# Overflow spans of the count aggregates as three bf16 products each, without the cast of their blocks to fp32

### What is the reference?

```python
def gcn_conv(x, src, dst, W, b, n):
    h = x @ W                                   # 256 -> 128, then 128 -> 64
    loop = jnp.arange(n, dtype=src.dtype)
    s = jnp.concatenate([src, loop])
    d = jnp.concatenate([dst, loop])
    deg = jax.ops.segment_sum(jnp.ones(s.shape, h.dtype), d, num_segments=n)
    dinv = jnp.where(deg > 0, jax.lax.rsqrt(jnp.maximum(deg, 1.0)), 0.0)
    norm = dinv[s] * dinv[d]
    msg = h[s] * norm[:, None]
    out = jax.ops.segment_sum(msg, d, num_segments=n)
    return out + b
...
x = jax.nn.relu(batch_norm(gcn_conv(x, src, dst, W1, b1, n), g1, be1))
x = jax.nn.relu(batch_norm(gcn_conv(x, src, dst, W2, b2, n), g2, be2))
```

### What was edited?

An overflow block is multiplied as it was loaded, in bf16, with the three bf16 parts of its source tile one after the other into the same bank, in place of one fp32 product with the fp32 values. The fp32 copy and its semaphore go; the ring of overflow groups has 3 buffers in place of 2, and ScalarE loads a group when the last products on its buffer are done.

```diff
@@ -1395,17 +1395,16 @@
 
     nc = c.nc
     stage = Stage()
-    R, RO, A = 3, 4, 2
+    R, RO, A = 3, 4, 3
     groups = OVERFLOW // LOAD
     sb = lambda n, shape, dt=F32: s.enter_context(nc.sbuf_tensor(f"{tag}_{n}", shape, dt))
     blocks, more = sb("blocks", [P, R, T, 128], BF16), sb("more", [P, A, LOAD, 128], BF16)
-    more_f = sb("more_f", [P, A, LOAD, 128])
     from_at, to_at = offsets
     wide = PARTS * width
     ps = [c.banks[4 + b][:, 0:wide] for b in range(2)]
     ps_o = [c.banks[b][:, 0:width] for b in range(RO)]
-    used, chain, taken, cast, summed, added = (
-        c.semaphore(f"{tag}_{n}") for n in ("used", "chain", "taken", "cast", "summed", "added"))
+    used, chain, taken, summed, added = (
+        c.semaphore(f"{tag}_{n}") for n in ("used", "chain", "taken", "summed", "added"))
     arrived, more_in = ([c.semaphore(f"{tag}_{n}{b}") for b in range(r)] for n, r in (("arrived", R), ("more_in", A)))
     PER_TILE = -(-OVERFLOW // T)
     EVERY = T // PER_TILE
@@ -1427,18 +1426,12 @@
 
         for g in range(A):
             load_more(g)
-        casts = [max(0, g * LOAD // PER_TILE - 1) for g in range(groups)]
+        loads = [(g - A + 1) * LOAD // PER_TILE for g in range(groups)]
         for t in range(T):
-            for g in range(groups):
-                if casts[g] != t:
-                    continue
-                act.wait_ge(more_in[g % A], 16 * (g // A + 1))
-                if g >= A:
+            for g in range(A, groups):
+                if loads[g] == t:
                     act.wait_ge(summed, (g - A + 1) * LOAD)
-                nc.scalar.copy(more_f[:, g % A, :, :], more[:, g % A, :, :]).then_inc(cast, 1)
-                if g + A < groups:
-                    act.wait_ge(cast, g + 1)
-                    load_more(g + A)
+                    load_more(g)
             if aside is not None:
                 aside.scalar_tile(act, t)
         if aside is not None:
@@ -1475,11 +1468,13 @@
             g, k = divmod(o, LOAD)
             source = pe.value_load(from_at[0:1, o:o + 1], min_val=0, max_val=(T - 1) * width)
             if k == 0:
-                pe.wait_ge(cast, g + 1)
+                pe.wait_ge(more_in[g % A], 16 * (g // A + 1))
             if o >= RO:
                 pe.wait_ge(added, o - RO + 1)
-            nc.tensor.matmul(ps_o[o % RO], more_f[:, g % A, k, :], flat_of(values[:, :, :])[:, ds(source, width)],
-                             start=True, stop=True).then_inc(summed, 1)
+            for j in range(PARTS):
+                mm = nc.tensor.matmul(ps_o[o % RO], more[:, g % A, k, :], split[:, ds(source * PARTS + j * width, width)],
+                                      start=(j == 0), stop=(j == PARTS - 1))
+            mm.then_inc(summed, 1)
 
         for t in range(T):
             left = list(slots_of(t))
```

### What did one profiled run look like?

How to read it: one execution, slowest core, us unless ns; L and a number is a source line. 1 busy time by engine, 2 the same in 40 slices (tenths; PEclk the granted TensorE clock), 3 DMA queues, 4 the chain that set the end, 5 groups by cost and what they waited for, 6 DMA issues and landing times. The chain is left out here.

```text
span 2511.7 us, 39228 instructions
## 1 busy us (share of the span) xinstructions
PE 1673.6 (67%) x9409; PEld 1292.4 (51%) x9410; DVE 1227.2 (49%) x2801; ACT 731.8 (29%) x1766; POOL 640.9 (26%) x665
## 2 busy tenths in 40 slices
PE   0354367777777741299999990268882488963997
PEld 0233245555555541188888880145551366622996
DVE  8999777667676543111111112553347322255335
ACT  3344144444444320023232230121101111112443
POOL 0242257777777614400000006300002000010000
PEclk9965589889888755599999995559995688955998
DMA  5100035555555601445455442213320233201000
GB/s 196 56 21 21 19 106 157 151 155 155 157 153 162 129 13 47 136 169 202 172 189 187 171 167 73 73 40 130 126 89 0 82 126 121 95 1 38 5 17 31
DMA packets 96854, 259.70 MB, mean 103 GB/s; under 512 B 22388, under 2 KB 51244, under 8 KB 88442
## 3 DMA queue, kind: packets, MB, share of 16 engines
q1 hardware_dynamic: 59202, 175.45, 18.9%
q0 software_dynamic: 33920, 70.62, 11.0%
q10 hardware_dynamic: 3640, 12.54, 1.3%
HBM read 201.22 MB, written 57.23 MB: 103 GB/s over the span
## 5 line engine op out<-in xcount | busy, mean ns | idle before, releaser
L1090 POOL DMA_INDIRECT g0a_got<-support,g0a_idx x440 | 417.4, 949 | 173.4 <-issue 129.2
L1149 PE MATMUL psum<-g0a_got,g0a_hot 128*125 128x256 f32 x880 | 282.8, 454 | 112.4 <-DMA g0a_got<-support,g0a_idx 108.5
L1149 PEld LDWEIGHTS psum<-g0a_got,g0a_hot 128*125 128x125 f32 x880 | 164.7, 210 | 212.9 <-DMA g0a_got<-support,g0a_idx 186.4
L1460 DVE TENSOR_TENSOR g_acc<-g_acc,psum 125x128 f32 (+1 forms) x392 | 99.8, 255 | 292.9 <-PE psum L1481 199.2
L1738 PE MATMUL psum<-f0e_rows_t,f0e_w 128*128 128x256 f32 x1024 | 228.0, 381 | 2.4 <-DMA f0e_w<-in_f_w 2.4
L1750 PE MATMUL psum<-f0e_w,f0e_hidden 128*128 128x256 f32 x1024 | 226.3, 379 | 0.0
L1738 PEld LDWEIGHTS psum<-f0e_rows_t,f0e_w 128*128 128x128 f32 x1024 | 195.7, 191 | 29.7 <-DMA f0e_w<-in_f_w 2.8
L1750 PEld LDWEIGHTS psum<-f0e_w,f0e_hidden 128*128 128x128 f32 x1024 | 192.1, 190 | 24.8
L1786 POOL DMA_INDIRECT f0c_got<-results,f0c_idx x50 | 61.5, 1229 | 488.5 <-ACT f0c_idx L1776 477.6
L1073 ACT ACTIVATE g0a_hot<-g0a_match,g0a_by 128x125 f32<-128x125 bf16 x440 | 132.2, 385 | 161.2 <-DVE g0a_match L1109 161.2
L1118 DVE TENSOR_TENSOR x_now<-x_now,psum 125x256 f32 x220 | 92.2, 419 | 172.9 <-PE psum L1149 132.4
(11 more groups left out here) (377 smaller groups left out, 2715.1 us busy)
## 6 DMA issues: line engine op xcount, KB each, us to landing
f0e_w<-in_f_w SPq DMA_DIRECT2D x64, 1024.0 KB, 7.2
counts<-g1n_blocks SPq DMA_DIRECT2D x44, 608.0 KB, 3.4
g1b_blocks<-counts SPq DMA_DIRECT2D x25, 781.2 KB
g1f_blocks<-counts SPq DMA_DIRECT2D x25, 781.2 KB
slots<-fill_zero SPq DMA_DIRECT2D x33, 256.0 KB, 3.7
f0e_rows<-slots SPq DMA_DIRECT2D x33, 256.0 KB
results<-f0e_y SPq DMA_DIRECT2D x32, 256.0 KB, 7.3
g0a_got<-support,g0a_idx POOLq DMA_INDIRECT x440, 3.0
```

What stands on the lines that cost most here:

```text
L1090: nc.gpsimd.indirect_dma_start(out=got[:, h * H + k, :], out_offset=None, in_=values, in_offset=bass.IndirectOffsetOnAxis(ap=idx[:, h, k:k ...
L1149: mm = nc.tensor.matmul(ps[b], hot[:, k, :], got[:, k, :], start=(e == 0), stop=(e == 1))
L1460: V.tensor_tensor(there, there, ps_o[o % RO][0:P, :], ALU.add).then_inc(added, 1)
```

### What were the times without the change?

| | |
|---|---|
| time, median of 3 runs | 2509.2 us (2506.94 to 2512.89) |
| profiled execution: its own time, span | 2513.44 us, 2511.7 us |
| PE busy | 1673.6 us (67%) |
| DVE busy | 1227.2 us (49%) |
| ACT busy | 731.8 us (29%) |
| first to last static product of g1b | 1676.7 to 1878.1 us |
| first to last static product of g1f | 1979.4 to 2195.8 us |
| casts of overflow blocks to fp32, in each of the two | 14 of 1685 ns, 23.6 us |

### What was expected?

The prediction took the loads to bound both stages that multiply stored count blocks. About 5 us off the lag behind the last load in each gave 2509 - 10 = 2499 us, range 2487 to 2511 us.

### What happened to the run time?

The kernel now needs 1.7% more time.

The changed kernel takes 2552.53 us (2549.55 to 2555.4) against 2508.49 us for the kernel before in the same comparison: ratio 1.0173, 95% interval 1.0153 to 1.0192, slower by 44 us. The prediction was 2499 us.

What follows compares the result with a forecast made beforehand.

Steps and rivals of the forecast that it cites:

- An fp32 overflow product costs 0.38 us and three bf16 products 0.16 to 0.22 us, so TensorE gains some 40 us in each stage.: In both stages multiplying stored count blocks, about 0.2 us less PE time for each of 196 products, mostly becoming waiting.
- The loads set the pace before; TensorE waits 23.9 us for blocks in the second stage.: In both count-block stages, a row tile's 1.06 MB takes 8.1 us at 130 GB/s; PE waits before second-stage static products.
- VectorE's chain of 0.82 us per overflow sum stays as a floor.: In both stages, each sum takes 0.29 us after 0.53 us waiting for its predecessor; some 7.6 us a tile with static sums.
- The lag behind the last load shrinks by 5 us in each stage.: At each count-block stage's end, computing after the last load falls from 12 us toward 6 us, saving about 5 us.
- The casts on ScalarE are off the path.: In each count-block stage, the casts' 23.6 us of ScalarE time does not set the pace.
- The strongest way to the other side is a lower clock, 2529 us.: In both stages, PE's clock halves after waits and tiles outgrow loads by 0.4 us each; chance of slower 0.09.

### Why was the prediction wrong?

The measured change was a ratio of 1.0173, 44 us slower; 10 us faster had been forecast.

**The main cause.** TensorE's own instruction stream became the bound. In the traces every product whose address comes from a register has a register instruction ahead of it, and TensorE's sequencer takes register instructions, weight loads and products one after the other. The change makes three such products of one, 0.124 us apart. A step of the loop (a table load, an overflow block, three static products) grew on the sequencer from 0.78 to 1.04 us, in both stages. Eight such steps are 8.3 us, longer than the loads of a tile take: a tile of the first stage took 8.1 us before and 8.5 us after. With the three products kept but their addresses fixed (all read source tile 0), the kernel took 2508.28 us, ratio 0.9981 to the kernel before (0.9971 to 0.9991): the whole loss is gone. One product with a register address and the columns of all three took 2510.25 us, ratio 0.9992. And in the second stage steps were 1.02 to 1.03 us long at a granted clock of 1.00, and 1.01 to 1.05 us at 0.50 with that stage's fp32 products left out, so the array didn't set the step. The second stage lost more; by its trace this is for the most part its fp32 products at the lower clock, which held the sequencer up, as told below.

The Trainium skill, "Perfetto Trace Analysis", section "Sequencer Loop", says that a sequencer reads its instructions one after the other, pushes those for the engine into a queue, and itself executes control instructions. By that rule register work takes time from the issue of products; the trace agrees, with 0.43 us of idle array before each overflow weight load and no semaphore behind it.

**Step by step.**

- *An fp32 overflow product costs 0.38 us and three bf16 products 0.16 to 0.22 us, so TensorE gains some 40 us in each stage.* This is the step that failed. TensorE was priced by the busy time of its array alone, and the price of issuing was put at nothing. At register addresses the three products are issued 0.124 us apart, and the step grew by 0.26 us on the sequencer. The array's gain was too high as well: the 0.38 us is the length of two records that overlap with the static products around them. At the pace of the array a step took 0.71 us before and 0.65 us with no register work on TensorE, so the gain is about 0.06 us and not 0.2 us, some 10 to 12 us in the first stage; in the second 0.44 us became 0.33 us, some 21 us (both estimated from 196 steps). The signs were in the profile before: one 37 ns register instruction recorded for every overflow product, and a step of 0.78 us on the sequencer, already longer than the array's 0.71 us. The 92.2 us that the overflow products sat idle with "issue" would not have been enough of a sign: with one bf16 product in place of three it was 174.2 us, at 2509.37 us for the kernel.
- *The loads set the pace before; TensorE waits 23.9 us for blocks in the second stage.* The first half is right. With all register work on TensorE left out, it waited 49.3 us for blocks within the second stage and 29.4 us in the first, at a DMA share of 0.32, and the kernel still took 2507.81 us. Of the 23.9 us only 8.2 us lie within the stage; the rest is a wait ahead of its first product.
- *VectorE's chain of 0.82 us per overflow sum stays as a floor.* Right where it acts: with fixed addresses 50 of 171 steps of the first stage take 0.80 to 0.84 us, the length of this chain, while 69 take 0.64 to 0.68 us.
- *The lag behind the last load shrinks by 5 us in each stage.* The mechanism needs TensorE to be faster than the loads, which it wasn't. The size was off as well: with fixed addresses the ratio of 0.9981 is worth 5 us, not 10. The time from the issue of the last row of blocks to the last static product fell there from 20.3 to 20.0 us in the first stage and from 19.4 to 17.8 us in the second.
- *The casts on ScalarE are off the path.* Right: with one product in place of three and no casts the kernel took 2509.37 us, ratio 0.9987.
- *The strongest way to the other side is a lower clock, 2529 us.* The direction was that of the result, the reason was another. The first stage lost its 11.5 us at a granted clock of 0.99. In the second the lower clock had a part, but over the fp32 products at the end of the tiles, and not after waits for blocks, of which none was left within the stage.

**Why the second stage lost 31.0 us and the first 11.5 us.** The second has three fp32 products at the end of each tile. Without them the changed kernel's second stage took 221.8 us in place of 247.4 us, 5.4 us above the 216.4 us that it took before, with them. Their mean had risen from 421 to 611 ns, as the granted clock between 2000 and 2160 us fell from 0.87 to 0.80, and the lower clock fell on these products: in 20 of the 25 tiles one step of the sequencer is 2.2 to 2.6 us long beside them in place of 1.04 us. One tile within the stage had them wholly at full clock, between tiles that had them mostly at the lower one. There they took 1.53 us and not 2.56 us, no step grew, and the tile took 8.5 us, where its neighbours took 10.1 and 9.8 us. So the trace puts the larger part of what the second stage lost on the fp32 products at the lower clock. This reading rests on one tile: no run held the clock up, and why it fell is not shown.

**The loads.** The DMA share of 0.31 to 0.32 at the floor is what 5 of 16 engines would give, always busy (0.3125). The Trainium skill, "DMA: Bandwidth & Descriptors", section "Why a DMA increments its semaphore by 16 and not by 1", says that a transfer uses the largest number of engines up to 16 that divides the slowest dimension of both sides. For the 125 partitions of these loads that is 5, and the trace agrees. No run here tried another split of the loads.

### What carries over to other kernels?

Price a change on TensorE twice: in the array's time, and in the instructions that its sequencer has to issue. Where addresses come from registers, one wide product can be worth more than several narrow ones, even at the same number of columns: here a ratio to the kernel before of 0.9992 against 1.0173, though with two of the three parts left out of VectorE's sums. A wide product whose three parts are all added was not run. Before removing work from an engine, look for what it waits for; a kernel whose loads run at a constant share from end to end gives little back for faster products, but any engine close behind the loads can still become the new bound.

### What did the runs show of the hardware?

- A product with a register address costs 0.124 us of TensorE's sequencer when such products of 64 or 128 columns follow each other, its register instruction of 46 ns included; at fixed addresses the three weight loads together take 0.17 to 0.19 us. The 0.124 us is the same in a stage at a mean granted clock of 0.99 and in one at 0.53.
- A table entry loaded into a TensorE register costs the sequencer about 300 ns for the load and 151 ns for the arithmetic on it.
- Three fp32 products of 256 columns (six records) took 1.53 us at a granted clock of 1.00 and 2.56 us where it fell to 0.50. In the second case a step of TensorE's sequencer took 2.47 us in place of about 1.04 us.
- In the second stage without its fp32 products the granted clock stayed at a mean of 0.53 from 2000 to 2160 us, although PE showed 148.83 us busy of 160 us. PE's busy time didn't show that it was waiting for instructions: the records of products overlap and cover the gaps.
